# An adaptive-norm transformer block: loads, turns and row scales of its first stage in another order

**Trace summary.** How to read it: one execution, slowest core, us unless ns; L and a number is a source line. 1 busy time by engine, 2 the same in 40 slices (tenths; PEclk the granted TensorE clock), 3 DMA queues, 4 the chain that set the end, 5 groups by cost and what they waited for, 6 DMA issues and landing times.

```text
span 531.6 us, 19022 instructions; the slowest of 8 cores (527.6 to 531.6 us)
## 1 busy us (share of the span) xinstructions
PE 498.0 (94%) x7858; PEld 214.5 (40%) x7858; DVE 464.9 (87%) x1355; ACT 356.5 (67%) x728; POOL 235.2 (44%) x459
## 2 busy tenths in 40 slices
PE   2799696999999999999999999999999999998986
PEld 2566342333333333333333333333333333565554
DVE  6858769999999999999999999999999766999994
ACT  6298400788888888888887888888888886222220
POOL 4045401454465677667776542223323333842102
PEclk9899968899999999999999999999999999999998
DMA  8933867114234242441332514334322000000000
GB/s 230 287 127 121 197 164 141 56 32 135 91 90 138 59 119 67 116 148 48 119 105 77 148 48 119 111 90 129 105 63 61 3 3 1 0 11 10 20 12 30
DMA packets 22742, 48.26 MB, mean 91 GB/s; under 512 B 4768, under 2 KB 14336, under 8 KB 22656
## 3 DMA queue, kind: packets, MB, share of 16 engines
q1 hardware_dynamic: 20608, 46.90, 31.1%
q0 software_dynamic: 2048, 0.15, 0.3%
HBM read 40.92 MB, written 5.96 MB: 88 GB/s over the span
## 4 chain that ended last, share of the span: by engine, by line
PE 72%; DVE 14%; ACT 4%; DMA 3%; POOL 3%; issue 2%; SPq 0%; DVEq 0%; POOLq 0%; ACTq 0%
PE p_acc L764 23%; PE p_log L752 15%; PE p_log L743 14%; PE p_max L734 10%; PE p_log L778 4%; DVE part_out L1046 2%; DMA k_scr<-part 2%; PE pv L450 1%; DVE qd L1193 1%; DMA q_st<-q_scr 1%; ACT bump L305 1%; ACT hT L315 1%; DVE f_raw L1189 1%; DVE f_raw L1187 1%; DVE f_raw L1180 1%
## 5 line engine op out<-in xcount | busy, mean ns | idle before, releaser
L1046 DVE CUSTOM_DVE_ANT_0 part_out<-p_max,sum_tab 128x512 bf16<-128x512 f32 x512 | 323.5, 687 | 24.1 <-PE p_max L734 23.7
L979 ACT ACTIVATE probs<-p_log 128x512 f32<-128x512 f32 x512 | 265.7, 604 | 65.5 <-PE p_log L752 64.8
L734 PE MATMUL p_max<-k_st,q_st 48*32 48x512 f16 x2048 | 183.1, 389 | 7.0 <-DMA q_st<-q_scr 4.7
L743 PE MATMUL p_log<-q_st,k_st 50*32 50x512 f16 x2048 | 160.5, 383 | 2.1 <-DVE p_acc L1097 2.1
L752 PE MATMUL p_log<-bias_win,pick 64*32 64x512 f16 x2048 | 159.6, 380 | 0.0
L764 PE MATMUL p_acc<-probs,v_st 128*17 128x512 f32 x1024 | 134.8, 598 | 0.0
L743 PEld LDWEIGHTS p_log<-q_st,k_st 50*32 50x32 f16 x2048 | 44.2, 91 | 120.0 <-ACT probs L979 103.8
L734 PEld LDWEIGHTS p_max<-k_st,q_st 48*32 48x32 f16 x2048 | 51.4, 91 | 59.3 <-DVE part_max L1046 39.1
L1269 POOL DMA_DIRECT2D q_st<-shiftT x64 | 37.1, 580 | 77.6 <-ACT shiftT L959 77.3
L752 PEld LDWEIGHTS p_log<-bias_win,pick 64*32 64x32 f16 x2048 | 52.1, 93 | 19.2 <-issue 0.2
L1276 POOL TENSOR_SCALAR neg_max<-row_max 128x4 f32<-128x4 f32 x32 | 7.1, 223 | 88.7 <-DVE row_max L1054 88.6
(11 more groups left out here) (167 smaller groups left out, 556.5 us busy)
## 6 DMA issues: line engine op xcount, KB each, us to landing
bias_win<-g_scr SPq DMA_DIRECT2D x64, 190.0 KB, 2.9
sum_tab<-g_scr SPq DMA_DIRECT2D x16, 736.0 KB, 4.4
k_st<-k_scr SPq DMA_DIRECT2D x30, 192.0 KB, 3.8
k_scr<-part SPq DMA_DIRECT2D x8, 384.0 KB, 4.4
q_st<-q_scr SPq DMA_DIRECT2D x32, 96.0 KB, 3.5
X<-in_x SPq DMA_DIRECT2D x4, 512.0 KB, 11.4
q_scr<-part SPq DMA_DIRECT2D x4, 384.0 KB, 3.1
f_raw<-in_w_gu SPq DMA_DIRECT2D x1, 1408.0 KB, 15.7
```

The source lines that it names most:

```text
L734: last = nc.tensor.matmul(p_max[lo:lo + COLS, n % MAX_SLOTS, :], q_st[side:side + STACK, b, at + lo:at + lo + COLS], k_st[side:side + STAC ...
L743: nc.tensor.matmul(p_log[lo:lo + COLS, bank_of(i, POS_LOG[kt]), :], k_st[side:side + rows, stack(i), kt * P + lo:kt * P + lo + COLS], q_st ...
L979: nc.scalar.activation(probs[:, kt, :], p_log[:, bank_of(i, POS_LOG[kt]), :], ACT.Exp).then_inc(s_prob, 1)
L1046: nc.vector.tensor_tensor_reduce(out=part_out[:, slot, :], in0=p_max[:, slot, :], in1=sum_tab[:, buf(s), at:at + CH], scale=1.0, scalar=-3 ...
```

**Timings so far.**

| what | value |
|---|---|
| time, median of 3 | 534.88 us (534.49 to 591.75) |
| profiled execution: its time | 533.57 us |
| profiled execution: its span on the slowest core | 531.6 us (all cores 527.6 to 531.6) |
| TensorE busy | 498.0 us, 94% |
| VectorE busy | 464.9 us, 87% |
| ScalarE busy | 356.5 us, 67% |
| GpSimd busy | 235.2 us, 44% |
| first score product of TensorE | 66.80 us |

**Computes.**

```python
mod = (silu(c) @ wmod).reshape(4, 6, 1, 256)
sa, ca, ga, sb, cb, gb = (mod[:, k] for k in range(6))
ga, gb = (sign(g) * maximum(abs(g), 0.25) for g in (ga, gb))
h = layernorm(x) * (1 + ca) + sa                  # x: 4 x 2048 x 256
k, v, q = split(h @ w_in.T, 3)                    # 16 heads of 16
bias[h, i, j] = sum_k amp[h, k] * exp(-abs(sharp[h, k]) * (off[h, k] - (i - j)) ** 2)
x = x + ga * softmax(q @ k.T / 4 + bias) @ v
h = layernorm(x) * (1 + cb) + sb
x = x + gb * fp4_linear(silu(fp4_linear(h, w_gate)) * fp4_linear(h, w_up), w_down)
```

**Change tried.** The first chunk of rows is loaded ahead of `small`, in two halves with a semaphore each. VectorE takes the statistics of the first rows before it touches `small`; the sharpness and the replicated condition are made between its variance and its reciprocal, and the four bumps that VectorE squares come behind the first normalised rows. TensorE turns the first chunk in query order for all rows, then in reversed order, and waits for normalised rows one tile of 128 at a time; ScalarE modulates each order on its own. Of the twelve squares on ScalarE five stand behind the first root and seven behind the second. The statistics of the last two chunks are taken between the first products, and their scales are computed on GpSimd with a power and one refining step, where VectorE and a root on ScalarE made them before.

```diff
--- before.py
+++ after.py
@@ -150,7 +150,7 @@
...
-        def ln_statistics(dve, link, t0, t1, s_var, s_sqrt, turn):
+        def ln_statistics(dve, link, t0, t1, s_var, s_sqrt, turn, between):
...
             msum, mdif, sq, m2, var = (ln_tmp[:, k, t0:t1] for k in range(5))
@@ -162,6 +162,8 @@
             nc.vector.scalar_tensor_tensor(out=var, in0=sq, scalar=0.25, in1=m2,
...
+            if between:
+                between()
             dve.wait_ge(s_sqrt, turn)
...
             link(nc.vector.scalar_tensor_tensor(out=nmr[:, t0:t1], in0=msum, scalar=-0.5, in1=rstd[:, t0:t1],
@@ -178,6 +180,7 @@
             gval = sb("gval", [P, GW], fp32)
...
             gpart = sb("gpart", [P, 2, GW], fp16)
+            halves = sb("halves", [P, 2 * TPC], fp32)
             hn = sb("hn", [P, 2, TPC, D], fp32)
...
             part = sb("part", [P, 2 * FC, PARTS, CH], fp16)
@@ -214,20 +217,22 @@
             s_qk, s_hi, s_rest, s_mid, s_lo = (sem(n) for n in ("s_qk", "s_hi", "s_rest", "s_mid", "s_lo"))
...
-            ln_groups = [(0, 1), (1, 2), (2, NCK)]
-            assert NCK > 2
+            s_x0a, s_tpf, s_hTq, s_warm, s_rows1, s_scales1 = (sem(n) for n in ("s_x0a", "s_tpf", "s_hTq", "s_warm", "s_rows1", "s_scales1"))
+            assert NCK == 4 and NC == 2
             def first_sync(sp):
-                def load_x(g):
-                    sp.dma_start(X[:, g * TPC:(g + 1) * TPC, :],
-                                 x_in[g * CH:(g + 1) * CH, :].rearrange("(t p) d -> p t d", p=P)).then_inc(s_x[g], 16)
+                def load_x(g, k0=0, k1=TPC, done=None):
+                    t0, t1 = g * TPC + k0, g * TPC + k1
+                    sp.dma_start(X[:, t0:t1, :],
+                                 x_in[t0 * P:t1 * P, :].rearrange("(t p) d -> p t d", p=P)).then_inc(done or s_x[g], 16)
...
+                load_x(0, 0, TPC // 2, s_x0a)
+                load_x(0, TPC // 2, TPC)
                 sp.dma_start(small[:], small_in[:, :]).then_inc(s_small, 16)
-                load_x(0)
                 load_wmod(0, 2, s_wmod01)
...
                 for g in range(1, NCK):
@@ -272,10 +277,40 @@
             def first_gpsimd(pool):
...
                 nc.gpsimd.memset(v_st[:, :, :, HD:HD + 1], 1.0)
+                nc.gpsimd.memset(halves[:], -0.5).then_inc(s_scales1, 1)
+                pool.wait_ge(s_scales1, 1)
+
+                def scales_of_last_chunks():
+                    t0, t1 = NC * TPC, NCK * TPC
+                    even, odd = ln_stat[:, t0:t1, 0:3], ln_stat[:, t0:t1, 3:6]
+                    msum, root, sq, m2, var = (ln_tmp[:, k, t0:t1] for k in range(5))
+                    count = [1]
+
+                    def link(ins):
+                        count[0] += 1
+                        ins.then_inc(s_scales1, 1)
+                        pool.wait_ge(s_scales1, count[0])
+                    pool.wait_ge(s_bn, NCK)
+                    link(nc.gpsimd.tensor_tensor(msum, even[:, :, 1], odd[:, :, 1], ALU.add))
+                    link(nc.gpsimd.tensor_tensor(m2, even[:, :, 2], odd[:, :, 2], ALU.add))
+                    link(nc.gpsimd.tensor_tensor(sq, even[:, :, 1], odd[:, :, 1], ALU.subtract))
+                    link(nc.gpsimd.tensor_tensor(sq, sq, sq, ALU.mult))
+                    link(nc.gpsimd.tensor_scalar(m2, m2, 1.0 / D, EPS, ALU.mult, ALU.add))
+                    link(nc.gpsimd.tensor_single_scalar(sq, sq, 0.25, ALU.mult))
+                    link(nc.gpsimd.tensor_tensor(var, sq, m2, ALU.add))
+                    link(nc.gpsimd.tensor_tensor(root, var, halves[:, :], ALU.pow))
+                    link(nc.gpsimd.tensor_tensor(sq, root, root, ALU.mult))
+                    link(nc.gpsimd.tensor_tensor(sq, sq, var, ALU.mult))
+                    link(nc.gpsimd.tensor_scalar(sq, sq, -0.5, 1.5, ALU.mult, ALU.add))
+                    link(nc.gpsimd.tensor_tensor(rstd[:, t0:t1], root, sq, ALU.mult))
+                    link(nc.gpsimd.tensor_tensor(sq, msum, rstd[:, t0:t1], ALU.mult))
+                    nc.gpsimd.tensor_single_scalar(nmr[:, t0:t1], sq, -0.5, ALU.mult).then_inc(s_rows1, 1)
...
                         n = first_unit[g] + j
+                        if n == 3:
+                            scales_of_last_chunks()
                         pool.wait_ge(s_hi, n + 1)
...
                                                        ALU.mult).then_inc(s_lo, 1)
@@ -284,14 +319,15 @@
                 act.wait_ge(s_small, 16)
...
-                for k in range(KD, KG):
-                    nc.scalar.activation(bump[:, k, :], rel, ACT.Square, bias=offs[:, k:k + 1],
-                                         scale=-1.0).then_inc(s_sqa, 1)
-
-                def root(n):
-
-                    act.wait_ge(s_var, n + 1)
-                    t0, t1 = (g * TPC for g in ln_groups[n])
+                def squares(k0, k1):
+                    for k in range(k0, k1):
+                        nc.scalar.activation(bump[:, k, :], rel, ACT.Square, bias=offs[:, k:k + 1],
+                                             scale=-1.0).then_inc(s_sqa, 1)
+
+                def root(g):
+
+                    act.wait_ge(s_var, g + 1)
+                    t0, t1 = g * TPC, (g + 1) * TPC
                     nc.scalar.activation(ln_tmp[:, 1, t0:t1], ln_tmp[:, 4, t0:t1], ACT.Sqrt).then_inc(s_sqrt, 1)
...
                 def bumps(k0, k1):
@@ -305,10 +341,21 @@
                         nc.scalar.activation(bump[:, k, :], bump[:, k, :], ACT.Exp,
...
+                def modulate_rows(r):
+
+                    if r == 0:
+                        act.wait_ge(s_tpf, 1)
+                        act.wait_ge(s_col, 1)
+                    else:
+                        act.wait_ge(s_tp, 1)
+                    for f in range(FC):
+                        last = nc.scalar.activation(hT[:, 0, f, r, :], pT[f][:, r, :], ACT.Identity,
+                                                    bias=mod_col[:, 0, f:f + 1], scale=mod_col[:, 1, f:f + 1])
+                    last.then_inc(s_hTq if r == 0 else s_hT, 1)
+
                 def modulate(g):
...
                     act.wait_ge(s_tp, g + 1)
-                    act.wait_ge(s_col, 1)
                     after(act, s_v, g - 1)
...
                     for f in range(FC):
@@ -329,9 +376,11 @@
                                   QK_SCALE).then_inc(s_mid, 1)
...
                 root(0)
+                squares(KD, KD + 5)
+                modulate_rows(0)
+                modulate_rows(1)
                 root(1)
-                modulate(0)
-                root(2)
+                squares(KD + 5, KG)
                 for g in range(NCK):
...
                     for j in range(len(units) + 1):
@@ -369,26 +418,27 @@
...
                 link = chain(dve, s_chain1)
-                dve.wait_ge(s_small, 16)
-
-                link(nc.vector.tensor_single_scalar(nsh[:], sharp, -1.0, ALU.mult))
-                nc.vector.tensor_tensor(nsh[:], sharp, nsh[:], ALU.min).then_inc(s_neg, 1)
-                link(nc.vector.tensor_tensor(bump[:, 0:KD, :], offs[:, 0:KD].unsqueeze(2).broadcast_to((P, KD, GW)),
-                                             rel.unsqueeze(1).broadcast_to((P, KD, GW)), ALU.subtract))
-                nc.vector.tensor_tensor(bump[:, 0:KD, :], bump[:, 0:KD, :], bump[:, 0:KD, :], ALU.mult).then_inc(s_sqk, 1)
-                dve.wait_ge(s_silu, 1)
-                nc.vector.tensor_copy(c_rep[:], c_act[:].unsqueeze(2).broadcast_to((P, FC, P))).then_inc(s_rep, 1)
-
-                def statistics(n):
-                    g0, g1 = ln_groups[n]
-                    for g in range(g0, g1):
-                        dve.wait_ge(s_x[g], 16)
-                        for k in range(TPC):
-                            t = g * TPC + k
-                            last = nc.vector.bn_stats(ln_stat[:, t, :], X[:, t, :])
-                        last.then_inc(s_bn, 1)
-                    dve.wait_ge(s_bn, g1)
-                    ln_statistics(dve, link, g0 * TPC, g1 * TPC, s_var, s_sqrt, n + 1)
+
+                def row_moments(g):
+                    dve.wait_ge(s_x0a if g == 0 else s_x[g], 16)
+                    for k in range(TPC):
+                        if g == 0 and k == TPC // 2:
+                            dve.wait_ge(s_x[0], 16)
+                        t = g * TPC + k
+                        last = nc.vector.bn_stats(ln_stat[:, t, :], X[:, t, :])
+                    last.then_inc(s_bn, 1)
+
+                def sharpness():
+                    dve.wait_ge(s_small, 16)
+                    link(nc.vector.tensor_single_scalar(nsh[:], sharp, -1.0, ALU.mult))
+                    nc.vector.tensor_tensor(nsh[:], sharp, nsh[:], ALU.min).then_inc(s_neg, 1)
+                    dve.wait_ge(s_silu, 1)
+                    nc.vector.tensor_copy(c_rep[:], c_act[:].unsqueeze(2).broadcast_to((P, FC, P))).then_inc(s_rep, 1)
+
+                def statistics(g):
+                    row_moments(g)
+                    dve.wait_ge(s_bn, g + 1)
```

(39 more changed lines are left out.)

**Predicted.** It took ScalarE as the chain from the second chunk's modulation, its work unchanged, so about 3 us won reach the first score products and carry through untouched TensorE and VectorE work: 531.9 us, range 530.2 to 534.3.

**Effect.** Change in run time: +2.0%.

The changed kernel takes 544.55 us (median of 4; 544.32 to 546.4) against 534.69 us before: ratio 1.0202, 95% interval 1.0166 to 1.0237. The interval leaves open whether the loss is over 2%. The profiled execution has a span of 542.9 us, before 531.6.

A forecast was written before the change was run, and what follows sets the result against it.

The forecast's parts named there:

- The step that failed: Behind the first 67 us the diff touches nothing, so first-stage gains or losses carry to the end; none reaches 2% (10.7 us).
- The loads: First stage: modulation weights still land at 9.54 us, rows are ready near 10.5, turning starts at 13.1; 1.4 us won.
- The turns: First chunk: query order first hides 2.30 us of modulation and its wait; products start near 18.2 us, 3.6 us earlier.
- The squares: ScalarE: seven squares (3.6 us) precede the first product's eviction, at 23.4; second chunk's modulation near 27.6, 3 us won.
- GpSimd: Strongest way to slower: fourteen chained operations from near 31.7 us, needed near 37, at 0.8 us each end near 43; about 538 us.
- The moved statistics: First stage: VectorE's statistics of the last rows move into its idle time; no size given.

**Why the prediction was wrong.**

The prediction was 531.9 us, 3 us faster; measured were 544.55, against 534.69.

**The step that failed.** It said that behind the first stage the kernel does work that the diff does not touch, "so whatever is won or lost in the first stage is carried to the end as it is", and that nothing there reaches 2%. The main cause of the measured time is that the granted TensorE clock falls to 0.81 of full speed inside this stage, on some pairs of cores (0 and 1, 2 and 3, ...), and stays low to about 183 us. In the profiled execution the cores with that clock have a median span of 542.3 us and the others 533.1. The slowest of the first kind lies 9.3 us above the slowest of the second (542.9 against 533.6), and that one 2.0 us above the slowest core before (531.6); the two make up the 11.3 us between the profiled spans. Over five executions the cores with that clock have a median of 542.75 us and the others 532.15. Most of the loss falls between 100 and 200 us: 1944 matmuls on a core with the low clock, 2126 on one without. In each of nine executions of the changed kernel on two occasions at least one pair of cores fell (28 of 36 pairs); of the 120 pairs compared of the kernel before, none.

**What brings the fall.** The turns in query order, put alone into the kernel before, brought it to 17 of 20 pairs and 547.54 us. The changed kernel with the GpSimd scales left out had it on 10 of 20 (544.00 us), with its turns as before on 3 of 24, and with both undone on none of 40 (535.20 us). So on this one chip the turns in query order, with the earlier products that they allow, are the larger part of the cause. On another chip the changed kernel's clock fell only at 48 to 52 us, after TensorE had stood still for GpSimd. There the change makes the clock fall too, on 15 of 16 pairs, but which part of it does so was not tried.

**What stays open.** What the limit answers to was not settled. It is not shown whether it takes the order of the turns, the earlier start at 19.4 us or the full clock of the first products. The kernel before with small products in its wait starts them at full clock at 21.46 us and took 532.92 us without a fall, but on a third chip, where the changed kernel itself was not run. The loads beside the first products are not needed for the later fall: spread away from them, all 16 pairs still fell, in the profiled execution at 47.9 to 49.5 us on the eight cores. Whether they matter to the fall at 23 us is open.

**The loads.** It said that the modulation weights would still land at 9.54 us, as the bytes ahead of them stay the same. On core 4, the core of that reading, they landed at 10.81, in the median of the eight cores at 10.4 against 9.9 before. The rows ahead of them now come in two loads; that this is the reason is not shown. The turning was predicted at 13.1 and began at 14.22 on core 4 (14.48 before), at 13.8 in the median. This term of 1.4 us was worth 0.3 on that core and 0.7 in the median.

**The turns.** It said that query order first would hide the modulation and start the products 3.6 us earlier, perhaps at full clock. They start 2.4 us earlier on core 4 (19.38 against 21.80 us), 3.1 us earlier in the median, and run in 3.67 us instead of 5.37. The mechanism was right and the size a little too large.

**The squares.** It said that seven squares ahead of the first eviction would leave 3 us of win at the second chunk's modulation. That came at 28.91 against 30.66 on core 4, 1.75 us earlier, and 2.5 us earlier in the median. None of it reached the first score products, which came at 68.5 us in the median against 66.2.

**GpSimd.** It named GpSimd's fourteen operations as the strongest way to a slower kernel, at 0.8 us each. The kernel before runs the same fourteen in its last stage, on half as many columns, in 10.0 us (457.91 to 467.93), 0.7 us each; here they ran from 33.33 to 39.84 us, 0.47 us each, the power alone 1.67. That was enough to use up the win: VectorE had nothing to do for 1.61 us, and TensorE stood still for 1.97, on cores that kept their clock for 3.7 us with half clock behind it. But the prediction misread the row that told it when VectorE needs the result. The normalisation at 40.05 us before was that of the fourth chunk; the third had been normalised at 23.68 and lay ready when TensorE turned it at 39.99. The change takes the scales of both from GpSimd, so the third chunk is normalised at 39.93, right ahead of its turns. With the GpSimd operations left out, TensorE still waits 1.76 us there, and cores that kept their clock ended at 528.9 us in the median instead of 532.15; in the kernel before the median core takes 530.1. So the way was right, although it is the smaller part of the loss, and the move of the third chunk was left out of the sum.

**The moved statistics.** It said that VectorE would take the last statistics in its idle time. It did, but the normalisation of the last chunk also moved one chunk later, to 52.68 us, ahead of a part that the last stores wait for. With the turns and the scales both undone the kernel takes 535.20 us, ratio 1.0021 (1.0009 to 1.0032): what remains of the change wins nothing.

**What to carry to other kernels.**

Read the granted clock by core and by stretch before believing that a gain in one stage is carried to the end: busy shares look the same at 0.81 and at 1.00, and it is the matmuls per stretch that tell. A shorter first stage on all cores can cost more later than it saves, and the time of eight cores is that of the pair that fell. Work that moves to an idle engine has to be done by the time that its reader comes: a chain of small operations there is priced by its slowest (here the power, 1.67 us) and by when its input and its place in the queue let it start.

**What the runs showed of the hardware.**

- A third TensorE clock, 0.81, granted to pairs of cores. From the first fall to the return to 1.00 it took 158.6 to 163.6 us on all 38 cores that fell in six profiled executions, when the fall came at 22.7 to 23.9 us as when it came at 47.8 to 52.3. There were stretches at 0.50 behind gaps, and TensorE was still busy at the return.
- Behind a wait of 2.48 us TensorE's first products took 5.37 us, with the clock at 0.50 from 22.0 to 25.4 us. With the wait filled by 2.84 us of small products they ran at 1.00, in 3.60 us, and the kernel was 0.3% faster with more work in it.
- VectorE's normalisation of four tiles takes 1.38 us alone and took 2.36 us at 39.93 us, while GpSimd made parts beside it. The Trainium skill, "SBUF — State Buffer", Who interferes with whom, has the rule: VectorE in a two-port mode and GpSimd share a pair of ports, and whoever issues first holds it. The trace agrees with the direction; in which mode VectorE ran, and which of the two held the ports at each moment, it does not show.
